# Four halves of one-hots in place of two in the sweeps of a graph network, and GpSimd reading the product signal itself

**Profile.** The page is one execution under the profiler, slowest core; times in us unless marked ns, Lnnn a source line. Parts: engine busy times, 40 slices in busy tenths (PEclk is TensorE's granted clock), DMA queues, the critical chain, the costliest instruction groups (busy, mean ns, idle before and its releaser), DMA issues.

```text
span 5341.5 us, 73559 instructions
## 1 busy us (share of the span) xinstructions
PE 2839.2 (53%) x17380; PEld 2209.1 (41%) x17390; DVE 2820.9 (53%) x6315; ACT 791.6 (15%) x3174; POOL 3486.1 (65%) x3922
## 2 busy tenths in 40 slices
PE   3443367763333474024445777758986664643333
PEld 2333366662333464024443333356464433533333
DVE  9889722223222388123334988886137756971111
ACT  1121100000000100000001555456100000640000
POOL 1778777766777777777774777655037774017775
PEclk9985555555555555555657999979996776876556
DMA  1211222221111384023333444534059997742223
GB/s 56 66 34 43 59 54 52 52 48 28 26 26 26 41 116 65 14 62 81 81 82 60 126 130 128 131 89 144 35 164 323 340 328 225 261 136 52 52 52 53
DMA packets 303757, 526.14 MB, mean 99 GB/s; under 512 B 89450, under 2 KB 172640, under 8 KB 296928
## 3 DMA queue, kind: packets, MB, share of 16 engines
q1 hardware_dynamic: 177960, 289.53, 18.9%
q0 software_dynamic: 125728, 235.82, 18.0%
HBM read 423.29 MB, written 101.80 MB: 98 GB/s over the span
## 4 chain that ended last, share of the span: by engine, by line
POOL 46%; issue 29%; DVE 11%; PE 7%; ACT 2%; DMA 1%; DVEq 1%; POOLq 1%; SPq 1%; ACTq 0%; PEldq 0%
POOL work L773 30%; POOL rec_by_dst L733 6%; POOL rec_by_src L733 4%; PE ps L2263 3%; POOL acc L773 3%; DVE acc L1520 2%; ACT work L1879 1%; POOL idx_slot L767 1%; PE ps L2042 1%; PE ps L2326 1%; DVE work L1448 1%; DVE work L941 1%; DVE work L990 1%; SPq L641 1%; PE ps L2301 0%
## 5 line engine op out<-in xcount | busy, mean ns | idle before, releaser
L1982 PE MATMUL ps<-work 128*128 128x128 f32 (+1 forms) x2496 | 705.0, 446 | 682.6 <-DMA work<-t_v,idx_slot 354.3
L773 POOL DMA_INDIRECT work<-t_h,idx_slot x832 | 801.2, 963 | 243.4 <-issue 221.4
L773 POOL DMA_INDIRECT work<-t_v,idx_slot x832 | 790.1, 950 | 240.1 <-issue 221.9
L1982 PEld LDWEIGHTS ps<-work 128*128 128x128 f32 x2496 | 587.2, 330 | 706.2 <-issue 706.2
L773 POOL DMA_INDIRECT work<-t_xl,idx_slot x416 | 407.9, 981 | 120.1 <-issue 111.0
L733 POOL DMA_INDIRECT rec_by_src<-sc_rec_s,sc_idx x392 | 409.1, 1044 | 113.3 <-issue 104.3
L733 POOL DMA_INDIRECT rec_by_dst<-sc_rec_d,sc_idx x392 | 397.7, 1015 | 113.2 <-issue 104.6
L2233 PE MATMUL ps<-big,work 128*128 x832 | 393.6, 617 | 129.0 <-DVE work L1448 128.1
L2301 PE MATMUL ps<-big,work 128*128 x832 | 330.8, 559 | 187.2 <-DVE aS L1581 113.1
L1056 DVE COPY relw<-rec_s 128x16 f32 x104 | 19.5, 188 | 724.0 <-PE ps L1982 723.4
L767 POOL COPY idx_slot<-rec_d 128x8 int32 (+1 forms) x208 | 47.6, 229 | 491.4 <-DMA t_h<-acc 307.5
(11 more groups left out here) (465 smaller groups left out, 6257.1 us busy)
## 6 DMA issues: line engine op xcount, KB each, us to landing
work<-rows_of_v_by_position SPq DMA_DIRECT2D x52, 1024.0 KB
work<-relT_by_dst SPq DMA_DIRECT2D x156, 256.0 KB
rows_of_h_by_position<-work SPq DMA_DIRECT2D x52, 512.0 KB
work<-rows_of_h_by_position SPq DMA_DIRECT2D x52, 512.0 KB
rows_of_v_by_position<-work SPq DMA_DIRECT2D x26, 1024.0 KB
rows_of_v_by_position<-acc SPq DMA_DIRECT2D x26, 1024.0 KB
work<-t_v,idx_slot POOLq DMA_INDIRECT x832
work<-relT_by_src SPq DMA_DIRECT2D x52, 256.0 KB
```

What stands on the lines that cost most here:

```text
L773: nc.gpsimd.indirect_dma_start(to, None, table, bass.IndirectOffsetOnAxis(ap=idx_slot[:, h * HU + k:h * HU + k + 1], axis=0)).then_inc(s_g ...
L1982: ins = M.matmul(psum_blocks[:, ds(b, 1), 0:width], oh[:, s, :], ring[:, h * HU + k, 0:width].unsqueeze(1), start=False, stop=False)
```

**Starting point.**

| what | us |
|---|---|
| median of 3 runs | 5342.21 |
| lowest and highest | 5340.82 and 5350.42 |
| profiled execution, its own time | 5343.23 |
| profiled execution, span | 5341.5 |
| GpSimd (POOL) busy | 3486.1 (65%) |
| TensorE (PE) busy | 2839.2 (53%) |
| VectorE (DVE) busy | 2820.9 (53%) |

**Task.**

```python
# layer 0: for hop 0 and 1, (hop + 1) times
def _spmm(row, col, val, v, n):
    return jax.ops.segment_sum(val[:, None] * v[col], row, num_segments=n)
...
# layer 1
msg = alpha[:, :, None] * xh[row]
out = jax.ops.segment_sum(msg, col, num_segments=n)
...
# layer 3
gathered = msg_src[src]
agg = jax.ops.segment_sum(gathered, dst, num_segments=n)
```

**Change tried.** The one-hots are kept for four halves in place of two; in layer 1, where other data lies behind them, in four separate pieces. VectorE waits for the product of half m-4 in place of m-2 (the starting credit of the product semaphore is 4 in place of 2). In the second layer 0 sweep and in layer 1 GpSimd waits for the product signal itself, and TensorE's wait for its own signal and the addition to the further semaphore are gone. For the ring slots GpSimd waits for the same product as before.

```diff
--- before.py
+++ after.py
@@ -130,7 +130,8 @@
         ring140 = carve(0, [U, 140])
         ring256 = carve(0, [U, 256])
         ring512 = [carve(0, [2 * HU, 512]), view(accf, 0, [2 * HU, 512])]
-        oh = carve(4480, [2 * HU, P])
+        oh = carve(4480, [S4 * HU, P])
+        oh_c = [carve(at, [HU, P]) for at in (4480, 5504, 6528, 8576)]
         ohTb = carve(7552, [2, HU * P], bf16)
         zero_b = carve(9664, [512], bf16)
         l0_small = carve(9920, [6, 32])
@@ -366,7 +367,7 @@
         EARLIER = {"L0h2": 1, "L3": 2, "L2D": 1}
         SHARED = {"L0h1": "sum", "L0h2": "sum", "L3": "sum", "L2A": "dot", "L2D": "dot"}
         HALVES = G * S4
-        RING = {"L0h2": 0, "L1C": HALVES, "L2A": 2 * HALVES, "L2C": 3 * HALVES, "L2D": 4 * HALVES + XH, "L2F": 5 * HALVES + XH}
+        RING = {"L2A": 0, "L2C": HALVES, "L2D": 2 * HALVES + XH, "L2F": 3 * HALVES + XH}
         CLOSED = {"L0h1": 1, "L0h2": 2, "L1C": 3, "L2F": 4, "L3": 5}
         KEPT = {"L0h1": 1, "L1C": 2, "L2C": 3}
         SCORED = {"L1": 1, "L2A": 2, "L2D": 3}
@@ -785,7 +786,7 @@
                         if name == "L2D" and isinstance(i, int) and i == 0 and h >= 2:
                             gate(ph("n2b_evac"), NB + 2 + (h - 1) * HU)
                     elif not (isinstance(i, int) and i == 0):
-                        gate(sig(name, "_product"), nth(name, i, h) - S4 + 3)
+                        gate(sig(name, "_product"), nth(name, i, h) + 1)
                     fetch(h, range(0, QU))
                     if nxt:
                         slots(*nxt, again)
@@ -1050,17 +1051,17 @@
 
                 def half(i, h):
                     m = nth(name, i, h)
-                    s = h % 2
                     dve.wait_ge(sig(name, "_product"), m + 1)
                     if weighted:
-                        V.tensor_copy(relw[:, s, :, 0:2], rec[o][:, tiles_of(i, h), 1:3]).then_inc(sig(name, "_weights"), 1)
+                        pair = relw[:, h % 2, :, h // 2 * 2:h // 2 * 2 + 2]
+                        V.tensor_copy(pair, rec[o][:, tiles_of(i, h), 1:3]).then_inc(sig(name, "_weights"), 1)
                         dve.wait_ge(sig(name, "_weights"), m + 1)
                         for k in range(HU):
-                            last = V.tensor_scalar(oh[:, s * HU + k, :], iota_p, relw[:, s, k, 0:1], relw[:, s, k, 1:2],
+                            last = V.tensor_scalar(oh[:, h * HU + k, :], iota_p, pair[:, k, 0:1], pair[:, k, 1:2],
                                                    ALU.is_equal, ALU.mult)
                         last.then_inc(sig(name, "_onehot"), 1)
                     else:
-                        one_hots(oh[:, s * HU:(s + 1) * HU, :], o, i, h, iota_p).then_inc(sig(name, "_onehot"), 1)
+                        one_hots(oh[:, h * HU:(h + 1) * HU, :], o, i, h, iota_p).then_inc(sig(name, "_onehot"), 1)
 
                 each_half(dve, half)
 
@@ -1379,7 +1380,7 @@
                 dve.wait_ge(ph("L1C_looked"), half_no(i, h) + 1)
                 rel_one_hots("L1C", i, h, ohTb[:, s, :]).then_inc(ph("rel_used"), 1)
                 dve.wait_ge(ph("L1C_product"), half_no(i, h) + 1)
-                one_hots(oh[:, s * HU:(s + 1) * HU, :], 1, i, h).then_inc(ph("L1C_onehot"), 1)
+                one_hots(oh_c[h], 1, i, h).then_inc(ph("L1C_onehot"), 1)
 
             def messages(i, h):
                 s = Steps(dve, ph("L1C_dve"), i, 5 * S4)
@@ -1967,7 +1968,7 @@
             def sweep_sums(name, o, width, degrees=False):
 
                 product = sig(name, "_product")
-                credit(pe, name, "_product", 2)
+                credit(pe, name, "_product", S4)
                 open_sums(7, True)
 
                 def half(i, h):
@@ -1976,15 +1977,12 @@
                     pe.wait_ge(s_gath[h], gathered(name, i))
                     for k in range(HU):
                         b = blocks[k]
-                        s = (h % 2) * HU + k
+                        s = h * HU + k
                         if degrees:
                             M.matmul(weights_sum[:, ds(b, 1)], oh[:, s, :], one_column[:, :], start=False, stop=False)
                         ins = M.matmul(psum_blocks[:, ds(b, 1), 0:width], oh[:, s, :], ring[:, h * HU + k, 0:width].unsqueeze(1),
                                        start=False, stop=False)
                     ins.then_inc(product, 1)
-                    if name in RING:
-                        pe.wait_ge(product, nth(name, i, h) + 3)
-                        pe.sem_inc(ph("ring_free"), 1)
 
                 each_half(pe, half)
                 open_sums(7, False).then_inc(ph("closed"), 1)
@@ -2171,8 +2169,8 @@
             rel_transpose(relF, 7)
             pe.wait_ge(s_rele, 3)
             pe.wait_ge(ph("sums_zero"), 2)
-            for what in ("_product", "_looked"):
-                pe.sem_inc(ph("L1C" + what), 2)
+            pe.sem_inc(ph("L1C_product"), S4)
+            pe.sem_inc(ph("L1C_looked"), 2)
             pe.sem_inc(ph("L1C_read"), 1)
             open_sums(7, True)
 
@@ -2185,11 +2183,9 @@
                 pe.wait_ge(ph("L1C_onehot"), m + 1)
                 pe.wait_ge(ph("L1C_dve"), m * 5 + 5)
                 for k in range(HU):
-                    last = M.matmul(psum_blocks[:, ds(blocks[k], 1), :], oh[:, (h % 2) * HU + k, :],
+                    last = M.matmul(psum_blocks[:, ds(blocks[k], 1), :], oh_c[h][:, k, :],
                                     ring140[:, h * HU + k, 0:F].unsqueeze(1), start=False, stop=False)
                 last.then_inc(ph("L1C_product"), 1)
-                pe.wait_ge(ph("L1C_product"), m + 3)
-                pe.sem_inc(ph("ring_free"), 1)
 
             ahead(pe, look_c, sums_c)
             open_sums(7, False).then_inc(ph("closed"), 1)
```

**Estimate beforehand.** GpSimd's own instructions were taken to set the pace of the four sweeps. From 5342.2 us, 1 us was removed and 1 us added for layer 1's copy overlap: about 5342 us, range 5331 to 5351.

**Effect.** The edit cost 0.54% of the run time.

The changed kernel takes 5374.53 us (median of 8 runs, 5365.20 to 5379.62) against 5344.42 us before (8 runs, 5340.82 to 5350.42). The ratio is 1.0054, with a 95% interval of 1.0043 to 1.0065: slower by about 29 us by that ratio, and by 30.1 us between the two medians. The profiled execution has a span of 5370.7 us against 5341.5 us.

A forecast was written before the change was run, and what follows sets the result against it.

The forecast's parts named there:

- GpSimd's own instructions set the pace of the sweeps: Four sweeps (two of layer 0, layer 1 messages, layer 3), 416 gathers each: GpSimd's issue sets their pace.
- the removed wait of TensorE and GpSimd's direct wait are off the path: Layer 0 gathers waited 0.2 us for TensorE in all, layer 1's list none; about 0.2 us was to go.
- The 1 us of hand-overs: Hand-overs removed from the path, put at perhaps 1 us, beside about 0.2 us of waits.
- in layers 0 and 3 the one-hots come at the same moment, only for a later half, and gain nothing: The same product event releases VectorE in every period once the sweep runs; only in layer 1 does work move.
- in layer 1 the f32 one-hot moves 3 us forward onto GpSimd's index copy: Layer 1: one-hot for the sums starts at 2603.99, not 2607.10, landing on the index copy at 2604.11.
- The wait of the copy under it: Layer 1 index copy: 0.1 us lost in each of 52 halves is 5 us, none if overlap is free; 1 us taken.
- The forecast's strongest rival: Layer 1 gathers lose their surplus, 416 x 0.031 us = 13 us, ending near 5329 us; chance of over 0.2% faster 0.12.

**Why the prediction was wrong.**

The kernel became 0.54% slower, and "within 0.2%", at 5342 us, was forecast.

- That GpSimd's own instructions set the pace of the sweeps (416 gathers each, in 52 halves of 8) held. In the layer 1 sweep they grew by 29.9 us (index copies 25.7, gathers 4.2), and the sweep by 30.0 us.
- That the removed wait of TensorE and GpSimd's direct wait are off the path held. With the one-hots of layer 1 back in the old order but both of these kept, the kernel took 5349.26 us, a ratio of 1.0002 to the kernel before (5347.26 us beside it). The 1 us of hand-overs that was to go did not show: the idle time before the gathers went from 240.1 to 240.0 us in layer 0 and from 120.1 to 120.0 us in layer 1.
- That in layers 0 and 3 the one-hots come at the same moment, only for a later half, and gain nothing, held. In the second sweep of layer 0 the work on a half's one-hots began 25.0 us ahead of its first gather in place of 4.8 us, two halves of 10.1 us earlier. Four halves in layer 1 alone, put into the kernel before, took 5374.44 us, as much as the whole change (5374.53 us).
- That in layer 1 the f32 one-hot moves 3 us forward onto GpSimd's index copy held too, and here one term was mis-sized. The wait of the copy under it was put at 0.1 us a half, 5 us in all, with 1 us taken for the sum. Measured: the copies rose from 294 to 788 ns, 0.49 us a half and 25.7 us in all. The 0.1 us came from a copy (0.33 in place of 0.21 us) that met the last part of a bf16 instruction of 0.49 us, and had ended 0.03 us after it. The copy waits for the end of VectorE's instruction, so the price is what is left of that instruction. The f32 one-hot lasts 1.22 us: had it begun at 2603.99 with the copy at 2604.11, as the forecast had them, the copy would have ended about 0.04 us after it, at 2605.25 or 1.14 us long.
- The forecast's strongest rival, that the new order would free the gathers of layer 1 of their surplus (981 against 950 ns) and end near 5329 us, itself below the stated range, pointed to a real loss. In the kernel before, 50 gathers that began under the f32 one-hot, which has two SBUF inputs, took 1.09 us on average. But the new order did not avoid this: 14 gathers that began under it took 1.70 us, the mean of all rose to 991 ns, and the copies were added to it.

The main cause of the outcome: in layer 1, VectorE no longer waits for TensorE's latest product before its f32 one-hot, so this instruction, with two inputs in SBUF, runs 3 us earlier, over GpSimd's index copy in most halves, and GpSimd, the engine that sets the pace, stands still until it ends. With nothing changed but the second input, read from PSUM, and two waits that order it against TensorE's look-up, 31 copies that began under the one-hot took 0.20 us each, where 36 such copies of the changed kernel took 0.93 us, and the kernel took 5338.98 in place of 5374.53 us. With the copy alone moved two gathers later the kernel took 5366.98 us, as a gather then began under the one-hot in its place (50 gathers, 1.50 us on average). The wait of VectorE that was removed, 167.1 us in layer 1, was not on the path, and it had kept the long instruction away from the copy.

The rule in the Trainium skill, SBUF - State Buffer, Practical consequences, is that a VectorE instruction with two SBUF inputs contends with a GpSimd instruction that reads SBUF, and one with at most one SBUF input, outside the 2-port modes, does not. The runs agree: the copy took 0.93 us under a one-hot with two SBUF inputs, and 0.20 us under one with a single SBUF input. The bf16 instruction reads only one tensor from SBUF, with a number for each partition, and held the copy all the same, to 0.33 us; whether it ran in a 2-port mode no run here shows.

**What to carry to other kernels.**

Giving an idle engine more buffers moves its work in time even where no wait of the bottleneck goes away: look at what the moved instruction will run over, and price an overlap with GpSimd by what is left of VectorE's instruction, not by the mean of another overlap. Where VectorE has room beside a GpSimd that sets the pace, keep one of the two operands in PSUM, or place the long two-input instruction so that GpSimd begins neither a gather nor a copy under it (this second way was not tried here). An overlap in the old trace that looks harmless proves little: before, a gather that began 0.11 us ahead of the f32 one-hot (2606.99 against 2607.10) took its usual 0.94 us, while one that begins inside it waits.

**What the hardware showed that was not expected.**

- A held-up GpSimd instruction ends at a fixed time after VectorE's: copies 0.03 to 0.05 us after it, gathers 0.80 to 0.85 us after it, wherever in the f32 one-hot they began, unless their own 0.94 us ended later. A gather that began 0.1 us after the start of the f32 one-hot took 1.94 us, one 0.5 us after it 1.53, one 0.79 us after it 1.24.
- A gather is open to this only at its beginning: those that began up to 0.03 us after the start of VectorE's scaling of the gathered rows (f32, 128x1024, two SBUF inputs) took 0.94 or 0.95 us, those 0.06 us after it 1.98 to 2.00 us, and at 0.04 and 0.05 us both were seen. On this edge, 0.01 us decides over 1.05 us. It may be why runs of one kernel spread over 16 us (5340.41 to 5356.31): the trace of the kernel before, at 5343.23 us, has 2 gathers of about 2 us, and that of the changed kernel with the old order put back in layer 1, at 5355.46 us, has 11. That this is the cause of the spread was not tried.
- An f32 one-hot of 128x1024 costs VectorE the same with its second input in PSUM (1.21 us) as in SBUF (1.22 us), so there the move is free for VectorE.
